# Cross attention of a fused two-layer block: queries made token by token and turned, scores on 32 rows, both probability halves in one product

### Which function is being tuned?

```python
def _L1_xattn_ref(q, latent_kv, Wq, Wkv_expand, Wout):
    qp = q @ Wq.T                                  # (b, 256, 256)
    k, v = jnp.split(latent_kv @ Wkv_expand.T, 2, axis=-1)
    ...                                            # 16 heads of 16 channels
    scores = jnp.einsum('bhqd,bhkd->bhqk', qh, kh) * inv_sqrt_d
    scores = jnp.where(causal, scores, jnp.finfo(scores.dtype).min)
    attn = jax.nn.softmax(scores, axis=-1)
    out = jnp.einsum('bhqk,bhkd->bqhd', attn, vh).reshape(b, sq, H)
    return out @ Wout.T
# whole block; between them sigmoid attention, dense + routed FFN, self attention + routed FFN
x = x + jnp.tanh(g_xattn[0]) * _L0_xattn_ref(ctx_512, _layernorm(x), ...)
x = x + jnp.tanh(g_ffn[0])   * _L0_ffn_ref(_layernorm(x), ...)
x = x + jnp.tanh(g_xattn[1]) * _L1_xattn_ref(_layernorm(x), ctx_512, ...)
x = x + jnp.tanh(g_ffn[1])   * _L1_ffn_ref(_layernorm(x), ...)
```

### What does the change do?

Queries are made with tokens on the partitions (6 products of 256 columns instead of 24 of 128), split by ScalarE and VectorE into `xq_rows`, turned by four transposes, and copied out whole. Scores take the 32 rows of a head directly. The high and low halves of the turned probabilities lie side by side, and one product of 256 columns takes both; the two sums stay apart in PSUM and VectorE adds them afterwards. The units of `OWN` now pair heads of two tiles on the same rows.

```diff
-        X_UNITS = [(OWN, tuple(range(h, h + 2))) for h in range(0, NHX, 2)] + \
-                  [(1 - OWN, tuple(range(h, h + 4))) for h in range(0, NHX, 4)]
+        X_UNITS = [(OWN, tuple(HPT * m + j for m in (2 * b, 2 * b + 1))) for b in range(MTX // 2) for j in range(HPT)] + \
+                  [(1 - OWN, tuple(HPT * m + j for m in range(MTX))) for j in range(HPT)]
...
+        X_DONE = [(OWN, 0, X_OWN // 2, 0), (OWN, 1, X_OWN, 0), (1 - OWN, 0, len(X_UNITS), 1), (1 - OWN, 1, len(X_UNITS), 1)]
+        def halves_at(slot):
+            return [(i, t, b, units) for i, (t, b, units, early) in enumerate(X_DONE) if slot == units + X_LAG_V - early]
... (GpSimd)
-            pool.memset(f32(xq), 0.0).then_inc(s["xzero"], 1)
... (ScalarE)
             def cross_queries(t):
-                for b in range(2):
-                    act.wait_ge(s["xq_mm"], b + (1 if t == OWN else 3))
-                    copy(xq_both[:, 2 * b:2 * b + 2, tokens(t)],
-                         bank(X_QUERIES[t][b], 0, 2 * P).rearrange("p (m c) -> p m c", m=2), s["xq_hi"], half_sign)
+                act.wait_ge(s["xq_mm"], 1 if t == OWN else T)
+                copy(xq_rows[t][:, :, 0, :], X_QUERIES[t].rearrange("p (h d) -> p h d", h=NHX), s["xq_hi"], HDX ** -0.5)
+            def turned_queries(t):
+                ms = slice(0, 2) if t == OWN else slice(0, MTX)
+                act.wait_ge(s["xq_tr"], 1 if t == OWN else 4)
+                copy(xq[:, ms, tokens(t)], (X_TURNED[OWN][0] if t == OWN else bank(7)).rearrange("p (m c) -> p m c", c=P),
+                     s["xq_act"])
... (TensorE)
             def cross_queries(t):
...
-                for m in range(MTX):
-                    for k in range(KT):
-                        c = k * MTX * P + m * P
-                        last = product3(bank(X_QUERIES[t][m // 2], m % 2 * P, (m % 2 + 1) * P), lambda l: part(j, l, c, c + P),
-                                        lambda r: xt_a[r][:, k, tokens(t)], start=k == 0, stop=k == KT - 1)
+                for k in range(KT):
+                    last = product3(X_QUERIES[t].rearrange("p (h d) -> p h d", h=NHX), lambda l: xt_a[l][:, k, tokens(t)],
+                                    lambda r: part(j, r, k * MTX * P, (k + 1) * MTX * P)
+                                    .rearrange("p (h r d) -> p h r d", h=NHX, r=2)[:, :, 0, :], start=k == 0, stop=k == KT - 1)
+                last.then_inc(s["xq_mm"], 1)
+            def turn_queries(t):
+                pe.wait_ge(s["xq_lo"], 1 if t == OWN else T)
+                src = f32(xq_rows[t]).rearrange("p h r d -> p (h r d)")
+                for m in range(MTX):
+                    last = pe.transpose(X_TURNED[t][m // 2][:, m % 2 * P:(m % 2 + 1) * P], src[:, m * P:(m + 1) * P],
+                                        ident[:, :])
...
-                        last = stacked(bank(X_SCORES[u % 3], e * width, (e + 1) * width), lambda _: xq[:, h, tokens(t)],
-                                       lambda r: xk[r][:, h // HPT, 0:width], start=False)
+                        m, j = divmod(h, HPT)
+                        last = stacked(bank(X_SCORES[u % 3], e * width, (e + 1) * width),
+                                       lambda _: xq[32 * j:32 * j + 32, m, tokens(t)],
+                                       lambda r: xk[r][32 * j:32 * j + 32, m, 0:width], start=False)
...
                         for b in range(blocks):
-                            c = slice((e * blocks + b) * P, (e * blocks + b + 1) * P)
-                            last = stacked(bank(X_VALUES[t], m * P, (m + 1) * P), lambda _: xval[:, b, h, :],
-                                           lambda r: xprob_t[u % 2][r][:, c], start=j == 0 and b == 0,
-                                           stop=j == HPT - 1 and b == blocks - 1)
+                            last = pe.matmul(bank(X_VALUES[t][m // 2], m % 2 * S, (m % 2 + 1) * S), xval[:, b, h, :],
+                                             xprob_t[u % 2][:, e * blocks + b, :, :].rearrange("p r c -> p (r c)"),
+                                             start=j == 0 and b == 0 and m % 2 == 0, stop=j == HPT - 1 and b == blocks - 1,
+                                             skip_group_check=True)
... (VectorE)
-            def put_queries(t, b):
-                m = slice(2 * b, 2 * b + 2)
-                dve.wait_ge(s["xq_lo"], b + (1 if t == OWN else 3))
-                for j in range(HPT):
-                    r = slice(32 * j, 32 * j + 32)
-                    dve.tensor_copy(xq[r].rearrange("p (m j) c -> p m j c", j=HPT)[:, m, j, tokens(t)],
-                                    f32(xq_both)[r, m, tokens(t)]).then_inc(s["xq_put"], 1)
...
+            queries_lo(OWN)
+            dve.wait_ge(s["xq_tr"], 2)
+            dve.tensor_copy(xq[:, 2:4, tokens(OWN)], X_TURNED[OWN][1].rearrange("p (m c) -> p m c", m=2))\
+                .then_inc(s["xq_dve"], 1)
...
-                for i, units in enumerate((X_OWN, len(X_UNITS))):
-                    if slot == units + X_LAG_V - i:
-                        t = X_UNITS[units - 1][0]
-                        dve.wait_ge(s["xohi"], i + 1)
-                        dve.tensor_tensor(xo_t[1][:, :, tokens(t)], bank(X_VALUES[t]).rearrange("p (m c) -> p m c", m=MTX),
-                                          f32(xo_t[0][:, :, tokens(t)]), ALU.subtract).then_inc(s["xolo"], 1)
+                for i, t, b, units in halves_at(slot):
+                    dve.wait_ge(s["xpv"], units)
...
+                    dve.tensor_reduce(xo_sum[b], bank(X_VALUES[t][b]).rearrange("p (m r c) -> p m c r", m=2, r=2), AX.X, ALU.add)\
+                        .then_inc(s["xosum"], 1)
+                for i, t, b, _ in halves_at(slot):
+                    dve.wait_ge(s["xohi"], i + 1)
+                    dve.tensor_tensor(xo_t[1][:, 2 * b:2 * b + 2, tokens(t)], xo_sum[b],
+                                      f32(xo_t[0][:, 2 * b:2 * b + 2, tokens(t)]), ALU.subtract).then_inc(s["xolo"], 1)
```

More of the change, by code:

```diff
@@ L83 @@
 WORK = 2 * LATE_RING + 48
-X_CUT, S_CUT = 2096, 5184
+X_CUT, S_CUT = 2608, 5184
 ROPE = ["q0", "k0", "q1", "q2", "q3", "k1"] + [f"q{_i}" for _i in range(4, NQ)]
@@ L133 @@
 FREE[CHUNK["xkv"]] = ("xkv_mm", 3)
-FREE[CHUNK["xq"]] = ("xq_mm", 2 * T)
+FREE[CHUNK["xq"]] = ("xq_mm", T)
 FREE[CHUNK["xo"]] = ("xout", T)
@@ L150 @@
     f0_gu f0_sil f0_hid f0_tr f0_ahi f0_alo f0_dn f1_gu f1_sil f1_hid f1_tr f1_ahi f1_alo f1_dn
-    xzero xkv_mm xq_mm xkv_hi xkv_lo xq_hi xq_lo xq_put xval_ready
-    xsc xnm xex xrc xpn xtr xphi xplo xpv xohi xolo xout
+    xkv_mm xq_mm xkv_hi xkv_lo xq_hi xq_lo xq_tr xq_act xq_dve xzero xval_ready
+    xsc xnm xex xrc xpn xtr xphi xplo xpv xosum xohi xolo xout
     k_mm v_mm q_mm rope_v q_sum k_sum rope_hi rope_lo v_hi v_lo q_tr q_hi q_lo
@@ L186, in flamingo_kernel @@
         cols = tables[:, at + XB:at + XB + 5 * KT].rearrange("p (a k) -> p a k", k=KT)
-        half_sign, second_half = (tables[:, at + XB + 5 * KT + i:at + XB + 5 * KT + i + 1] for i in range(2))
         gates, bias0 = on_all[:, 0:4], on_all[:, 4:5]
@@ L229, in flamingo_kernel @@
         xshift, xsum, xrec = (cf.take(4, HPT) for _ in range(3))
-        xq, xval = cr.take(NHX, S), cr.take(T, NHX, P)
-        xk, xv = cr.pair(MTX, S), cr.pair(T, H)
-        xprob_t = [cr.pair(512) for _ in range(2)]
+        xo_sum = [cf.take(2, P) for _ in range(2)]
+        xk = cr.pair(MTX, S)
+        xv, xval = cr.pair(T, H), cr.take(T, NHX, P)
+        xprob_t = [cr.take(4, 2, P) for _ in range(2)]
         xo_t = cr.pair(MTX, S)
-        xq_both = cr.take(MTX, S)
+        xq_rows = [cr.take(NHX, 2 * HDX).rearrange("p h (r d) -> p h r d", r=2) for _ in range(T)]
+        xq = cr.take(MTX, S)
         cf, cr = Cut(work, 0, S_CUT), Cut(work_r, S_CUT, WORK)
@@ L269, in flamingo_kernel @@
         S_SLOTS = range(2 * (NQ - 1) + WO_AT + 1)
-        X_QUERIES = {OWN: (5, 6), 1 - OWN: (7, 6)}
-        X_VALUES, X_OUT = {OWN: 5, 1 - OWN: 6}, {OWN: 7, 1 - OWN: 4}
+        X_ROWS_AT = {OWN: bank(6, 0, KT * P), 1 - OWN: bank(7, 0, KT * P)}
+        X_QUERIES = {OWN: bank(5, 0, H), 1 - OWN: bank(7, H, 2 * H)}
+        X_TURNED = {OWN: (bank(6, 0, 2 * P), bank(5, 2 * P, 4 * P)), 1 - OWN: (bank(7, 0, 2 * P), bank(7, 2 * P, 4 * P))}
+        X_VALUES, X_OUT = {OWN: (5, 6), 1 - OWN: (5, 7)}, {OWN: 6, 1 - OWN: 4}
         X_SCORES = (0, 1, 4)
-        X_SUM, X_ROWS, X_OWN_PUT, X_NORM, X_TURN, X_QUERY = 0, 2, 2, 4, 5, 6
+        X_SUM, X_ROWS, X_NORM, X_TURN, X_QUERY = 0, 2, 4, 5, 6
         X_OWN_OUT = X_OWN + X_LAG_V + 1
@@ L520, in rows_of_cross @@
                 act.wait_ge(s["tr_norm"], 2 if t == OWN else 3)
-                copy(xt_a[0][:, :, tokens(t)], bank(6, 0, KT * P).rearrange("p (k c) -> p k c", k=KT), s["xt_hi"])
+                copy(xt_a[0][:, :, tokens(t)], X_ROWS_AT[t].rearrange("p (k c) -> p k c", k=KT), s["xt_hi"])
             def cross_queries(t):
-                for b in range(2):
-                    act.wait_ge(s["xq_mm"], b + (1 if t == OWN else 3))
```

(79 more changed lines are left out.)

### What did one profiled run look like?

The page is one execution under the profiler, slowest core; times in us unless marked ns, Lnnn a source line. Parts: engine busy times, 40 slices in busy tenths (PEclk is TensorE's granted clock), DMA queues, the critical chain, the costliest instruction groups (busy, mean ns, idle before and its releaser), DMA issues.

```text
span 258.6 us, 3951 instructions; the slowest of 8 cores (253.4 to 258.6 us)
## 1 busy us (share of the span) xinstructions
PE 220.9 (85%) x1307; PEld 182.7 (71%) x1307; DVE 174.3 (67%) x404; ACT 148.6 (57%) x364; POOL 113.5 (44%) x92
## 2 busy tenths in 40 slices
PE   1898987898499698999699987799996787999995
PEld 0553765787386697998587866689985655777784
DVE  2733789767649669345577999898885436486562
ACT  2417793356447567742406689488894645666821
POOL 5110043504503956931451799877773500505410
PEclk9999999999689799558989999999997999999999
DMA  4999954103646002000200491253412089940000
GB/s 94 265 356 333 335 159 153 64 3 125 220 141 243 4 3 82 0 0 3 81 0 0 161 333 58 62 185 95 151 22 100 0 267 302 347 185 1 0 0 23
DMA packets 8996, 32.05 MB, mean 124 GB/s; under 512 B 2320, under 2 KB 2832, under 8 KB 8976
## 3 DMA queue, kind: packets, MB, share of 16 engines
q1 hardware_dynamic: 8976, 31.79, 37.3%
HBM read 31.66 MB, written 0.13 MB: 123 GB/s over the span
## 4 chain that ended last, share of the span: by engine, by line
PE 56%; DVE 19%; POOL 9%; issue 7%; ACT 7%; DMA 1%; SPq 0%; ACTq 0%; DVEq 0%; POOLq 0%
PE banks L627 29%; PE banks L684 4%; PE banks L632 4%; PE banks L631 4%; DVE w_raw_r L1000 3%; POOL work L388 3%; PE banks L635 3%; PE banks L807 3%; ACT w_hi L415 3%; POOL work L380 2%; PE banks L701 2%; POOL w_raw_r L338 2%; PE banks L709 2%; PE banks L890 2%; DVE work_r L1205 1%
## 5 line engine op out<-in xcount | busy, mean ns | idle before, releaser
L338 POOL TENSOR_TENSOR w_raw_r<-w_raw,w_hi 128x512 fp32r<-128x512 f32 (+4 forms) x30 | 46.1, 1539 | 23.5 <-ACT w_hi L415 23.5
L404 ACT ACTIVATE work_r<-banks 128x512 fp32r<-128x512 f32 x51 | 30.0, 599 | 31.3 <-PE banks L890 11.1
L415 ACT ACTIVATE w_hi<-w_raw 128x768 fp32r<-128x768 f32 (+4 forms) x49 | 45.9, 942 | 0.0
L1000 DVE TENSOR_TENSOR w_raw_r<-w_raw,w_hi 128x768 fp32r<-128x768 f32 (+2 forms) x27 | 32.6, 1219 | 2.1 <-ACT w_hi L415 1.7
L331 POOL TENSOR_TENSOR st<-st,neg_half 128x1 f32<-128x1 f32 (+1 forms) x14 | 7.9, 567 | 48.8 <-DVE st L965 48.8
L469 ACT ACTIVATE silu_out<-banks 128x256 f32<-128x256 f32 (+1 forms) x33 | 12.4, 380 | 29.0 <-PE banks L627 19.6
L627 PE MATMUL banks<-work_r 128*128 128x256 f32 (+1 forms) x144 | 28.2, 333 | 0.6 <-DVE work_r L1305 0.6
L631 PE MATMUL banks<-work_r 128*128 128x128 f32 (+1 forms) x80 | 26.7, 357 | 0.0
L1099 DVE SCALAR_TENSOR_TENSOR hidden<-silu_out,wexp,banks 128x128 f32<-128x128 f32 x48 | 14.5, 343 | 15.7 <-ACT silu_out L469 15.4
L627 PEld LDWEIGHTS banks<-work_r 128*128 128x128 f32 x144 | 22.5, 190 | 2.8 <-DVE work_r L1309 0.9
L632 PE MATMUL banks<-work_r 128*128 128x128 f32 (+1 forms) x80 | 24.0, 323 | 0.0
(11 more groups left out here) (210 smaller groups left out, 612.3 us busy)
## 6 DMA issues: line engine op xcount, KB each, us to landing
w_raw<-in_weights SPq DMA_DIRECT2D x18, 768.0 KB, 7.7
w_raw<-in_weights SPq DMA_DIRECT2D x20, 512.0 KB, 5.3
work<-in_weights SPq DMA_DIRECT2D x6, 768.0 KB, 13.4
w_raw<-in_weights SPq DMA_DIRECT2D x2, 384.0 KB, 14.8
tables<-in_tables SPq DMA_DIRECT2D x1, 576.0 KB, 14.3
on_all<-in_on_all SPq DMA_DIRECT2D x1, 404.0 KB, 9.7
x<-in_x SPq DMA_DIRECT2D x1, 256.0 KB, 4.5
work<-in_ctx SPq DMA_DIRECT2D x1, 128.0 KB, 2.2
```

The costliest lines, as they stand in the source:

```text
L338: ins = pool.tensor_tensor(part(j, 1)[:, c], raw_chunk(j)[:, c], f32(part(j, 0))[:, c], ALU.subtract)
L404: act.activation(dst, src, ACT.Copy, scale=scale).then_inc(done, 1)
L415: ins = act.activation(part(j, 0)[:, c], raw_chunk(j)[:, c], ACT.Copy)
L1000: ins = dve.tensor_tensor(part(j, 1)[:, c], raw_chunk(j)[:, c], f32(part(j, 0))[:, c], ALU.subtract)
```

### What were the times without the change?

| | before |
|---|---|
| time, median of 3 runs | 262.03 us (261.9 to 266.79) |
| the profiled execution | 260.5 us, span 258.6 us (core 3; the cores took 253.4 to 258.6 us) |
| busy share of the span | PE 85%, DVE 67%, ACT 57%, POOL 44% |
| mean granted TensorE clock | core 0: 0.973, core 3: 0.939 |
| last chain, by engine | PE 56%, DVE 19%, POOL 9%, issue 7%, ACT 7% |

### Did it help?

Run time went down by 3.0%.

The changed kernel takes 253.67 us (median of 4 runs, 253.1 to 255.71), the kernel before 263.99 us beside it (4 runs, 261.9 to 266.79). The ratio of the comparable runs is 0.9697, 95% interval 0.9604 to 0.979, about 8 us less. The profiled execution took 255.71 us with a span of 253.9 us, on core 4; the other seven cores took 250.6 to 251.4 us. The predicted time was 256.1 us.

What follows compares the result with a forecast made beforehand. The chain was taken as bound by VectorE's query-row copies in early slots and by TensorE late in the stage. Terms 1.5 + 1.4 + 2.5 + 2 - 1.5 gave 5.9 us off: 256.1 us, 8 times in 10 between 252.5 and 260.5.

Steps and rivals of the forecast that it cites:

- A product of 256 columns costs what one of 128 does: On TensorE, starts lie 0.12 us apart for wide products and 0.11 us for narrow, so the number of products counts.
- The round trip that replaces the first queries' products and copies: First queries: TensorE saving and four copies (1.7 us) off the path, against a trip to ScalarE and VectorE; 1.4 us less.
- the copies at 81 us: One of two further VectorE copy groups on the chain (81 and 99 us), 1.7 us each; 2.5 us taken for both.
- the other tile's queries: 24 query products, 2.69 us on the chain, become 6 wide ones and four transposes: 1.5 us less.
- 1.25 for copies: The second stretch's share of the 2.5 us taken for copy groups at 81 and 99 us.
- the values because TensorE bound the late units: Weighted values go from 8 products a unit to 4; four late units surely bound by TensorE, 2 us taken.
- less 0.5 for sums: New VectorE sums over both halves, in the slots before the stage's end: 0.5 us more.
- TensorE is the limit there: Late in the stage, from 104 to 108 us, TensorE is busy all 4.00 us, mostly at 1.2 GHz.
- I expect nothing of their 32 rows: Scores keep their number of products, so taking them over 32 rows was to bring no gain.
- The forecast's way to a slower kernel: Thinner TensorE stream gets 1.2 GHz through the stage and into the next, adding some 2 us: 264 us; slower, chance 0.04.
- The stage's end: The last two VectorE sums stand there, with smaller splits behind them: about 1 us more.

### Why was the prediction right in size and partly wrong in cause?

**Main cause.** The change made the kernel about 8 us faster (ratio 0.9697, interval 0.9604 to 0.979), first of all because TensorE keeps 2.4 GHz through most of the cross attention, and in second place because VectorE's copies of query rows left the path. The runs show that this clock sets the time; why the new products keep it they do not show. The stage went from 57.4 to 51.2 us (medians of the cores): 2.5 us in its first stretch, 5.1 us in the second, which holds most of the units, less 2.1 us given back at its end. In the second stretch the old kernel was granted 0.77 to 0.85 of the clock on seven cores and took 34.3 to 37.0 us; the eighth had 1.00 and took 30.5 us, the same as the new kernel. Its nearest twin came as late out of the first stretch (18.9 against 18.7 us), had the same pause of TensorE at 102 to 104 us, fell to 1.2 GHz behind it and took 34.3 us. TensorE waited in that pause for GpSimd's normalising, which followed four copies of query rows on VectorE; all eight cores of the old kernel had it, for 1.2 us, and seven fell behind it; in the new kernel three cores fell at that place, where the pauses are 0.4 to 0.6 us. With 20 idle products of 384 columns added in four of the old kernel's slots, and nothing taken away, the stretch fell to 33.5 us at a clock of 0.95 and the whole to a ratio of 0.9909 (interval 0.9846 to 0.9971); no core fell behind the pause. With only the value products of the new kernel taken apart again, the stretch took 32.6 us on a core at 0.95 and 39.3 us on one at 0.74, and the stage 57.2 us; the new kernel took 31.0 us there on cores at 0.94.

The Trainium skill, "TensorE: Matmul & The Clock Gate", Part 1, has the two levels, 1.2 and 2.4 GHz, and says that "the default state is throttled, and activity releases the throttle". The trace agrees with the levels. On the release it agrees only in part. In the old kernel with products added into a pause, the fall behind the pause was gone. But in the old kernel with 32-row scores and without the copies, a core stayed at 0.50 for 55.6 us while TensorE's records show it busy for 55.37 of them. The measurement decides: work on record at all times did not bring 2.4 GHz back there.

**"A product of 256 columns costs what one of 128 does": right.** The six query products of 256 columns start 0.12 us apart. The four joined value products of a unit take 0.72 us from the first start to the last end, the eight narrow ones of the old kernel 1.09 us: 0.37 us less at full clock, where 0.45 us was counted.

**The first stretch: right.** The round trip that replaces the first queries' products and copies, and the copies at 81 us, were to give about 2.7 us (1.4, and half of 2.5). It became 2.5 us. With the copies removed and the queries still made as before, the stretch took 14.3 us for 16.2 at about the same clock (0.88 and 0.89), and 13.4 to 13.5 us in the full change on the two cores at 0.87. So 1.9 us are the copies and 0.8 to 0.9 us the queries' products.

**The second stretch: near in size, wrong in cause.** The prediction counted 4.3 us there: 1.5 for the other tile's queries, 1.25 for copies, 2 for the values because TensorE bound the late units, less 0.5 for sums. Measured were 5.1 us, and at full clock old and new take the same 30.5 us. The old kernel's core at full clock had spent its first stretch at 0.64 and was 2.4 us late, so it might have carried work over. Two comparisons speak against it: its twin with the same late start took 34.3 us at 0.85, and in the old kernel with the added products a core that was about as late took the same 33.5 us at 0.95 as those that were not. The added products won back 2.2 us at the median although they cost 1.6 us at full clock. Products do count where the clock is low: with only the queries still made by 24 products the stretch took 34.4 us at 0.90, in the new kernel 31.6 us at 0.89. The step that failed is "TensorE is the limit there": it was the limit only at 1.2 GHz. The 1.2 GHz was taken as a given of the stretch, and was the thing that the change moved. That 4.3 us and 5.1 us lie near each other is luck.

**"I expect nothing of their 32 rows": wrong, twice.** The first 32-row product of a unit waits for its weights, 0.19 us in the unit read, and with scores over all 128 rows the stage of the new kernel is 49.4 us, 1.8 us shorter. That sum is mostly clock, as the first two stretches shorten by only 0.6 us. The Trainium skill, "TensorEngine Tiling (Array Packing)", Key Properties, says that changing the tiling mode drains TensorE; the trace agrees, as the weight load starts 0.30 us after the mask product of 128 rows and not beside it. Second, with 32-row scores in the old kernel, without the copies, in the new order of the units and with the values still narrow products, the clock went to 0.50 for most of the stage on four cores, and the kernel took 286.3 us against 262.4. Which of these pieces the clock follows was not taken apart there; in the new kernel, going back to 128 rows alone gave the third stretch 1.00 on six cores instead of two.

**The forecast's way to a slower kernel was real, but not for this one.** It was a thinner TensorE stream that is granted 1.2 GHz throughout, at 264 us. The old kernel with 32-row scores and without the copies did just that, and went much further than 264; joined values (275.9 us) took part of it back, and queries made token by token as well, which is the full change, the rest (253.7 us). Each part of the change was judged alone in the prediction; the clock is not a sum of parts.

**The stage's end: the term was mis-sized.** About 1 us was predicted for the sums. At full clock the third stretch is 5.7 us for 4.9, so 0.8 us; but on five of eight cores it is 7.0 us: TensorE waits for two sums (1.21 us), a copy and a rest, and then does its 12 output products in 2.95 us instead of 1.70, at a granted clock of 0.76 to 0.78 for the stretch. So the sums cost 0.8 us as work and 1.3 us more through the clock.

**From 6 us to 8.** The stage gives 6.2 us on the median core. The metric takes the slowest, and the clock had spread the old kernel's cores: 255.3 to 260.6 us in a run at 262.41 us, against 250.4 to 251.3 us in the new kernel's run at 253.1 us on another chip. Between these two the median core gains 7.8 us and the slowest 9.3 us, so a narrower spread gives more to the slowest core. How the step from 6 to 8 us divides between this and the stages behind was not measured.

**Left open.** Why the products of the full change hold the clock, and those of the kernels with a part of it do not, was not measured. Nor is it known why, behind the same pause, one core of the old kernel kept its clock and seven did not.

### What carries over to other kernels?

Where the granted clock differs between cores in the same stretch, compare those cores first, best two that entered the stretch alike: they price the clock without a new kernel, and show whether TensorE is a limit or only one at 1.2 GHz. Try a change of product shapes as a whole as well as in parts, since half of one can be worse than none (286 us against 262 here, and 254 with all of it). Where TensorE waits ahead of a stretch that falls to 1.2 GHz, a few idle products in a free bank are a cheap test, and here they paid for themselves (33.5 us for 35.7 in the stretch, though they cost 1.6 us at full clock).

### What did the runs show that was not expected?

- A TensorE that is busy all the time can stay at 1.2 GHz: 55.37 of 55.58 us busy at a granted clock of 0.50, with scores on 32 rows and values in products of 128 columns.
- The first 32-row product behind a 128-row one has its weight load exposed in the unit read: 0.53 us from the mask product to the second score product, 0.34 us with 128 rows.
- Adding 20 idle products of 384 columns to the old kernel made it 0.9% faster (interval 0.9846 to 0.9971).
- Two cores of one run with the same pause of TensorE came out of it at different clocks, and the stretch took 30.5 us on one and 34.3 us on the other.
